# Flamingo block on one core: sums of the feed-forward weight moved from the attention stage to the projections, its splits moved to the last slots of the attention, and the additions of the feed-forward reordered

**Profile.** How to read it: one execution, slowest core, us unless ns; L and a number is a source line. 1 busy time by engine, 2 the same in 40 slices (tenths; PEclk the granted TensorE clock), 3 DMA queues, 4 the chain that set the end, 5 groups by cost and what they waited for, 6 DMA issues and landing times.

```text
span 1701.9 us, 34151 instructions
## 1 busy us (share of the span) xinstructions
PE 1632.1 (96%) x10948; PEld 1396.7 (82%) x10948; DVE 1067.5 (63%) x1978; ACT 782.3 (46%) x2729; POOL 776.8 (46%) x603
## 2 busy tenths in 40 slices
PE   6899999999999999999999999998987999999998
PEld 6899999999999977777777777776765777777776
DVE  7554444444443566666666666677777677776775
ACT  4122222222222677777777777766752323333232
POOL 4131112111321455555555555544447766767666
PEclk9999999999999999999999999999999999999999
DMA  7755665556556866655555555777641212122121
GB/s 265 229 189 162 207 198 173 160 184 209 174 172 164 265 161 156 156 162 159 149 148 148 148 148 148 207 216 206 201 170 50 99 49 99 63 85 99 49 99 50
DMA packets 158802, 262.78 MB, mean 154 GB/s; under 512 B 18369, under 2 KB 106305, under 8 KB 158242
## 3 DMA queue, kind: packets, MB, share of 16 engines
q1 hardware_dynamic: 158754, 262.17, 51.8%
HBM read 178.20 MB, written 83.92 MB: 154 GB/s over the span
## 4 chain that ended last, share of the span: by engine, by line
PE 72%; DVE 10%; POOL 7%; issue 6%; ACT 3%; DMA 2%; SPq 1%; POOLq 0%; DVEq 0%; ACTq 0%
PE bank L664 30%; PE bank L723 18%; PE bank L802 8%; PE bank L688 6%; PE bank L677 5%; PE bank L704 3%; POOL x L1576 3%; DVE a_op_lo L1357 3%; POOL a_full L1562 3%; ACT probs L926 1%; DVE row_max L1225 1%; DMA queries<-q_ring_lo 1%; DVE stats L1324 1%; ACT x_full L987 1%; DVE w_block L1086 0%
## 5 line engine op out<-in xcount | busy, mean ns | idle before, releaser
L926 ACT ACTIVATE probs<-bank,neg_max 128x128 f32<-128x128 f32 x1024 | 362.8, 367 | 192.3 <-DVE neg_max L1228 192.0
L1512 POOL TENSOR_TENSOR probs<-probs,inv_sum 128x512 f32<-128x512 f32 x256 | 267.7, 1046 | 355.8 <-DVE inv_sum L1234 355.8
L664 PE MATMUL bank<-xT_hi,wq_hi 128*128 128x256 f32 x1024 | 292.6, 286 | 8.9 <-DVE q_ring_lo L1119 5.3
L664 PE MATMUL bank<-xT_lo,wq_hi 128*128 128x256 f32 x1024 | 291.2, 284 | 0.0
L664 PE MATMUL bank<-xT_hi,wq_lo 128*128 128x256 f32 x1024 | 291.2, 284 | 0.0
L1490 POOL TENSOR_TENSOR cT_lo<-cT_raw,cT_hi 128x1024 fp32r<-128x1024 f32 x31 | 93.1, 3015 | 337.4 <-ACT cT_hi L878 337.4
L1225 DVE TENSOR_REDUCE row_max<-bank 128x4 f32<-128x512 f32 x256 | 175.6, 686 | 91.4 <-PE bank L677 91.3
L903 ACT ACTIVATE q_ring_hi<-bank,bq_col 128x256 fp32r<-128x256 f32 x128 | 60.7, 475 | 327.5 <-PE bank L664 319.4
L926 ACT ACTIVATION_READ_ACCUMULATOR probs<-bank,neg_max 128x1 f32 x1024 | 208.4, 204 | 0.0
L664 PEld LDWEIGHTS bank<-xT_hi,wq_hi 128*128 128x128 f32 x1024 | 198.1, 193 | 9.6 <-DVE q_ring_lo L1119 5.5
L802 PE MATMUL bank<-w_op_hi,a_op_hi 128*128 128x512 f32 x448 | 180.4, 403 | 19.7 <-DVE a_op_lo L1357 11.3
(11 more groups left out here) (122 smaller groups left out, 3587.8 us busy)
## 6 DMA issues: line engine op xcount, KB each, us to landing
q_stack<-queries SPq DMA_DIRECT2D x96, 512.0 KB, 6.9
cT_raw<-in_ctx SPq DMA_DIRECT2D x32, 512.0 KB, 6.4
x_nat<-in_x SPq DMA_DIRECT2D x32, 512.0 KB, 6.8
raw_x<-in_x_t SPq DMA_DIRECT2D x32, 512.0 KB, 6.8
queries<-q_ring_hi SPq DMA_DIRECT2D x64, 256.0 KB, 2.6
queries<-q_ring_lo SPq DMA_DIRECT2D x64, 256.0 KB, 3.2
raw_x<-in_x SPq DMA_DIRECT2D x32, 512.0 KB, 8.7
attended<-x_out SPq DMA_DIRECT2D x32, 512.0 KB, 8.0
```

The source lines that it names most:

```text
L664: mm = nc.tensor.matmul(out, weights, data, start=(r == 0), stop=(r == GROUP_MM - 1))
L926: ins = nc.scalar.activation(m.probs[s % 4][:, j, :], m.score_ps[s % 2][:, j * P:(j + 1) * P], ACT.Exp, bias=m.neg_max[:, s, j:j + 1], sca ...
L1512: nc.gpsimd.tensor_tensor(m.probs[s % 4][:, :, :], m.probs[s % 4][:, :, :], m.inv_sum[:, s, :].unsqueeze(2).broadcast_to([P, GROUPS, P]), ...
```

**Starting point.**

| | before |
|---|---|
| median of 3 runs | 1705.43 us (1704.84 to 1707.18) |
| profiled execution, time | 1703.7 us |
| profiled execution, span | 1701.9 us |
| PE (TensorE matmul) busy | 1632.1 us, 96% |
| DVE (VectorE) busy | 1067.5 us, 63% |
| ACT (ScalarE) busy | 782.3 us, 46% |
| POOL (GpSimd) busy | 776.8 us, 46% |
| mean granted TensorE clock | 0.993 of full speed |

**Computes.**

```python
def reference(x, ctx, g_xattn, g_ffn, Wq, bq, Wk, bk, Wv, bv, Wo, bo, weight, bias, lora_A, lora_B, starts):
    def attention(q, c):              # 32 query heads, 8 key/value heads, head size 32
        Q, K, V = q @ Wq + bq, c @ Wk + bk, c @ Wv + bv
        ...
        w = softmax(einsum('bhgqd,bhkd->bhgqk', Q, K) / sqrt(32))
        return einsum('bhgqk,bhkd->bhgqd', w, V) @ Wo + bo
    def ffn(x):                       # weight 1024 x 1024, three adapters of rank 16, one per batch at most
        y = einsum('bsd,od->bso', x, weight) + bias
        return y + (x @ A[adapter].T) @ B[adapter].T
    x = x + tanh(g_xattn) * attention(layernorm(x), ctx)
    return x + tanh(g_ffn) * ffn(layernorm(x))
```

**Change tried.**

- The weight's blocks are loaded, summed and stored in projection pairs 11 to 14 (`BLOCK_LOADS`, `SUMS_MADE`, `SUMS_STORED`), with the blocks kept at 156 to 188 KB. The projection loop is unrolled from pair 11 on, and the attention loop is rolled up to step 29.
- Nothing of the weight is split before attention step 32. A11, S1, A12 and S4 are split in that step, one half of S4 at the start of the feed-forward on VectorE. The order of the splits is A11, S1, A12, ...
- The adapters' second matrix (`lb`) is loaded in step 30 and split at the start of the feed-forward, in one VectorE subtraction over 128 rows where there were one over 64 and a multiplication over the other 64.
- In the feed-forward VectorE makes the low part of S3 before the statistics of the next pair, and those of S1, S2 and S4 between the outputs. GpSimd makes the first three additions before the inverse deviation of the next pair, and the block sums of the next pair's S1 and S2 before the last two additions.

```diff
@@ -34,3 +34,3 @@
 
-BLOCKS_FROM = 24
+BLOCKS_FROM = 11
 GROUP_MM = KC * TERMS
@@ -146,3 +146,3 @@
         self.w_block = {block: home(f"w_block{block[0]}{block[1]}", [P, KC // 2, HALF], F32, at * KB)
-                        for block, at in (((0, 1), 92), ((0, 0), 100), ((1, 1), 108), ((1, 0), 116))}
+                        for block, at in (((0, 1), 156), ((0, 0), 164), ((1, 1), 172), ((1, 0), 180))}
         self.a_op, self.a_full = [], []
@@ -286,5 +286,6 @@
     body(Step(0))
-    with engine.Fori(0, PAIRS - 3) as loop:
+    with engine.Fori(0, BLOCKS_FROM - 1) as loop:
         body(Step(1, loop))
-    body(Step(PAIRS - 2))
+    for n in range(BLOCKS_FROM, PAIRS - 1):
+        body(Step(n))
     for s in range(FIRST_Q):
@@ -296,6 +297,6 @@
     body(Step(1))
-    with engine.Fori(0, BLOCKS_FROM // 2 - 1) as loop:
+    with engine.Fori(0, 14) as loop:
         body(Step(2, loop, 2))
         body(Step(3, loop, 2))
-    for n in range(BLOCKS_FROM, BATCHES + 1):
+    for n in range(30, BATCHES + 1):
         body(Step(n))
@@ -333,3 +334,3 @@
 
-WF_ORDER = (A11, A12, S1, S4, S3, S2, A22)
+WF_ORDER = (A11, S1, A12, S4, S3, S2, A22)
 WF_SUMS = (S3, S1, S2, A22)
@@ -347,3 +348,11 @@
     n = WF_ORDER.index(o)
-    return (sems[0], 2 * n + h + 1) if n < 2 else (sems[1], n - 1) if h else (sems[0], n + 3)
+    return (sems[0], h + 1) if n == 0 else (sems[1], n) if h else (sems[0], n + 2)
+
+
+
+BLOCK_LOADS = {(BLOCKS_FROM, 1): 0, (BLOCKS_FROM, 7): 1, (BLOCKS_FROM + 1, 1): 2, (BLOCKS_FROM + 1, 7): 3}
+SUMS_MADE = {(BLOCKS_FROM + 1, 2): (S3, 0), (BLOCKS_FROM + 1, 3): (S3, 1), (BLOCKS_FROM + 1, 10): (S1, 0),
+             (BLOCKS_FROM + 1, 11): (S1, 1), (BLOCKS_FROM + 2, 1): (S2, 0), (BLOCKS_FROM + 2, 2): (S2, 1),
+             (BLOCKS_FROM + 2, 3): (A22, 0), (BLOCKS_FROM + 2, 10): (A22, 1)}
+SUMS_STORED = {(BLOCKS_FROM + 2, 1): 0, (BLOCKS_FROM + 2, 7): 1, (BLOCKS_FROM + 3, 1): 2, (BLOCKS_FROM + 3, 7): 3}
 
@@ -468,3 +477,9 @@
                     spread_moments(i + 2, b)
+        if i.const() and (i.n, s) in BLOCK_LOADS:
+            load_block(BLOCK_LOADS[i.n, s])
+        if i.const() and (i.n, s) in SUMS_STORED:
+            store_sum(SUMS_STORED[i.n, s])
         if i.at(PAIRS - 2) and s == 11:
+            for n in range(4):
+                sp.wait_ge(g.wf_sum_stored[n], DMA)
             load_q_stack(Step(0))
@@ -558,8 +573,3 @@
             sp.dma_start(m.la[:, :, :], args["lora_a_t"].rearrange("(k p) r -> p k r", p=P)).then_inc(g.la_loaded, DMA)
-        for n in range(4):
-            if a.at(BLOCKS_FROM + n):
-                load_block(n)
-            if a.at(BLOCKS_FROM + 3 + n):
-                store_sum(n)
-        if a.at(BLOCKS_FROM + 4):
+        if a.at(BATCHES - 2):
             sp.wait_ge(g.lb_zeroed, 1)
@@ -568,8 +578,4 @@
                 sp.dma_start(m.lb_raw[rows, :], src).then_inc(g.lb_loaded, DMA)
-        if a.at(BATCHES - 2):
-            for n in range(3):
-                sp.wait_ge(g.wf_sum_stored[n], DMA)
             load_wf(A11)
         if a.at(BATCHES - 1):
-            sp.wait_ge(g.wf_sum_stored[3], DMA)
             load_wf(A12)
@@ -812,3 +818,3 @@
         if i.at(0) and q == 0:
-            pe.wait_ge(g.lb_lo, 2)
+            pe.wait_ge(g.lb_lo, 1)
         need(pe, g.u_lo, i.n * 2 + b + 1)
@@ -960,17 +966,8 @@
                 split_wo(6 + s)
-            if a.at(BLOCKS_FROM + 5) and s == 3:
-                act.wait_ge(g.lb_loaded, 3 * DMA)
-                nc.scalar.activation(m.lb_hi[:, :], m.lb_raw[:, :], ACT.Copy).then_inc(g.lb_hi, 1)
-            if a.at(BATCHES - 2) and s in (5, 7):
-                split_wf(A11, s // 2 - 2)
-            if a.at(BATCHES - 1):
-                if s in (2, 4):
-                    split_wf(A12, s // 2 - 1)
-                if s == 6:
-                    split_wf(S1, 0)
             if a.at(BATCHES):
-                if s == 0:
-                    split_wf(S1, 1)
-                if s in (4, 5):
-                    split_wf(S4, s - 4)
+                if s in (1, 2):
+                    split_wf(A11, s - 1)
+                if s in (3, 4, 5):
+                    for h in range(2):
+                        split_wf((S1, A12, S4)[s - 3], h)
                 if s >= 6:
@@ -1023,2 +1020,4 @@
             turned_high(i, A22)
+            act.wait_ge(g.lb_loaded, 3 * DMA)
+            nc.scalar.activation(m.lb_hi[:, :], m.lb_raw[:, :], ACT.Copy).then_inc(g.lb_hi, 1)
             for o in SUMS:
@@ -1184,2 +1183,4 @@
             variance(i + 2, 1)
+        if i.const() and (i.n, s) in SUMS_MADE:
+            wf_sum(*SUMS_MADE[i.n, s])
         if i.at(0) and s == 11:
@@ -1286,20 +1287,2 @@
                     split_wo(6)
-            for n in range(4):
-                if a.at(BLOCKS_FROM + 2 + n) and s in (2, 6):
-                    wf_sum(WF_SUMS[n], s // 4)
-            if a.at(BLOCKS_FROM + 5) and s == 4:
-                dve.wait_ge(g.lb_hi, 1)
-                nc.vector.tensor_scalar(m.lb_lo[LO_ROW:P, :], m.lb_hi[LO_ROW:P, :], 0.0, None, ALU.mult).then_inc(g.lb_lo, 1)
-                nc.vector.tensor_tensor(m.lb_lo[0:LO_ROW, :], m.lb_raw[0:LO_ROW, :], m.lb_hi[0:LO_ROW, :],
-                                        ALU.subtract).then_inc(g.lb_lo, 1)
-                dve.wait_ge(g.lb_lo, 2)
-            if a.at(BATCHES - 2) and s == 6:
-                split_wf(A11, 0)
-            if a.at(BATCHES - 1):
-                if s == 0:
-                    split_wf(A11, 1)
-                if s in (3, 5):
-                    split_wf(A12, s // 2 - 1)
-                if s == 7:
-                    split_wf(S1, 0)
             if a.at(BATCHES):
@@ -1309,2 +1292,8 @@
                     norm(Step(0), s // 4)
+                if s in (2, 3):
+                    split_wf(A11, s - 2)
+                if s == 4:
+                    split_wf(S1, 0)
+                if s == 5:
+                    split_wf(A12, 0)
                 if s == 7:
@@ -1312,3 +1301,2 @@
                     a_low(Step(0), A12)
-                    split_wf(S4, 0)
                     attended(Step(BATCHES - 1), 1)
@@ -1405,2 +1393,6 @@
                 sum_low(i, o)
+            split_wf(S4, 0)
+            dve.wait_ge(g.lb_hi, 1)
+            nc.vector.tensor_tensor(m.lb_lo[:, :], m.lb_raw[:, :], m.lb_hi[:, :], ALU.subtract).then_inc(g.lb_lo, 1)
+        sum_low(i, S3)
         row_stats2(i + 1, 0)
@@ -1410,3 +1402,2 @@
         norm(i + 1, 0)
-        sum_low(i, S3)
         if i.at(0):
@@ -1423,7 +1414,9 @@
         second_sum(i)
-        for q in range(1, 4):
-            outputs(i, q)
+        outputs(i, 1)
         a_low(i + 1, A22)
-        for o in (S1, S2, S4):
-            sum_low(i + 1, o)
+        sum_low(i + 1, S1)
+        outputs(i, 2)
+        outputs(i, 3)
+        sum_low(i + 1, S2)
+        sum_low(i + 1, S4)
 
@@ -1533,7 +1526,8 @@
                 split_wo(5 + s)
-            if a.at(BLOCKS_FROM) and s == 1:
+            if a.at(BATCHES - 2) and s == 1:
+                pool.wait_ge(g.projected, ALL_GROUPS)
                 nc.gpsimd.memset(m.lb_raw[:, :], 0.0).then_inc(g.lb_zeroed, 1)
             if a.at(BATCHES):
-                if s == 2:
-                    split_wf(S1)
+                if s in (3, 5):
+                    split_wf((S1, A12)[s // 2 - 1])
                 if s in (1, 4):
@@ -1581,6 +1575,5 @@
                 operand_sum(i, o)
+        for n in range(3):
+            add_part(i, n)
         inverse_std2(i + 1, 0)
-        add_part(i, 0)
-        add_part(i, 1)
-        add_part(i, 2)
         if i.at(0):
@@ -1594,6 +1587,9 @@
             split_wf(A22)
-        for n in range(5, 8):
-            add_part(i, n)
-        for o in SUMS:
-            operand_sum(i + 1, o)
+        add_part(i, 5)
+        operand_sum(i + 1, S1)
+        operand_sum(i + 1, S2)
+        add_part(i, 6)
+        add_part(i, 7)
+        operand_sum(i + 1, S4)
+        operand_sum(i + 1, S3)
 
```

**Predicted.** The prediction took TensorE to bound all three stages. Attention -12, transition +4, projections +1 and steady feed-forward -9 summed to -16 us, hence 1689 us, 8 times in 10 between 1679 and 1701.

**After the run.** New time over old: 0.9836, so faster.

| | before | after |
|---|---|---|
| median | 1705.47 us (4 runs) | 1678.14 us (4 runs, 1675.69 to 1679.03) |
| ratio | | 0.9836, 95% interval 0.9819 to 0.9853 |
| profiled execution, span | 1701.9 us | 1676.7 us |
| PE busy | 1632.1 us, 96% | 1627.2 us, 97% |
| DVE busy | 1067.5 us, 63% | 1040.6 us, 62% |

The kernel is 27.3 us faster. VectorE's busy time fell by 27 us although it has only two instructions fewer: the multiplication of the adapters' split (0.9 us) and one half split of A12 (1.2 us when undisturbed), which GpSimd now makes.

A forecast was written before the change was run, and what follows sets the result against it.

The forecast's parts named there:

- I expect 0.6 us a pair back: Steady feed-forward: of 1.24 us a pair that TensorE waits, 0.6 us comes back, 9 us in 15 pairs.
- That S3's low part would delay what stands behind it: Steady feed-forward: S3's low part leaves TensorE's path but now delays the normalised rows; counted within the 0.6 us a pair.
- About 12 of the 14 us come back: Attention: moving VectorE's sums to the projections and splits to step 32 recovers about 12 of 14 us TensorE lost.
- the forecast's three matmul counts: Attention: TensorE issues 234, 202 and 231 matmuls in three disturbed stretches, against 252 in 40 us undisturbed; 89 fewer, 14 us.
- The transition at 4 us longer: Step 32 and the feed-forward's start: added splits and the adapters' subtraction land where VectorE is busy, costing 4 us.
- where 1 was said: Projections: the extra work of the weight's block sums moved there costs 1 us.

**Why the prediction had the direction and not the size.**

The forecast was 1689 us, within 1679 to 1701, and the kernel took 1678.14: faster, as said, but by 27.3 us and not by 16.

**What made the kernel faster, above all, is one reordering on GpSimd.** Making the first three additions of a pair before GpSimd waits for the next pair's variance, in the kernel before and with nothing else changed, took it from 1704.62 to 1682.01 us: 22.6 us, where the whole change won 27.3. In the old order the variance is ready late, so GpSimd stands idle and then makes three additions exactly while VectorE writes the next pair's normalised rows and the low part of S3, one of the seven operands of the pair's product. The kernel before, one pair, VectorE and then GpSimd (start us, us, what, idle before and who ended it):

```profile
1394.38 1.67 DVE L1339 TENSOR_SCALAR x_row<-x,mean_var,rstd 128x1024 f32<-128x1024 f32 x1 [0.84 <-POOL rstd L1549]
1395.97 1.75 DVE L1357 TENSOR_TENSOR a_op_lo<-a_full,a_op_hi 128x512 fp32r<-128x512 f32 x1
```

```profile
1393.69 0.55 POOL L1549 TENSOR_TENSOR rstd<-var_eps,minus_half 128x1 f32<-128x1 f32 x1 [6.11 <-DVE var_eps L1336]
1394.21 4.67 POOL L1576 TENSOR_TENSOR x<-x,parts 128x512 f32<-128x512 f32 x3
```

The kernel after, the same rows of VectorE, and GpSimd's additions, which are over before they start:

```profile
1407.49 0.81 DVE L1327 TENSOR_SCALAR x_row<-x,mean_var,rstd 128x1024 f32<-128x1024 f32 x1 [0.84 <-POOL rstd L1543]
```

```profile
1401.29 4.01 POOL L1570 TENSOR_TENSOR x<-x,parts 128x512 f32<-128x512 f32 x3 [1.38 <-ACT parts L1015]
1406.81 0.55 POOL L1543 TENSOR_TENSOR rstd<-var_eps,minus_half 128x1 f32<-128x1 f32 x1 [1.50 <-DVE var_eps L1324]
```

The rows take 0.81 us instead of 1.67. With that reordering alone S3's low part also takes 0.69 us instead of 1.75:

```profile
1388.68 0.69 DVE L1357 TENSOR_TENSOR a_op_lo<-a_full,a_op_hi 128x512 fp32r<-128x512 f32 x1
```

The rows start 0.84 us after the variance in either order, so it is their length that changed, not their start: 1.9 us leave the chain on which TensorE waited, and the pair got 1.37 us shorter. Not every instruction is stretched: the two statistics of one input each that stood behind, at 1397.65 us, took 1.27 us beside the same additions, as they do without them. The Trainium skill, "SBUF — State Buffer", section "Who interferes with whom", has this as a rule: VectorE in a 2-port mode, or with two SBUF inputs against a GpSimd instruction that reads SBUF, contends with GpSimd for a shared pair of ports, and in the 2-port mode the one that issued first blocks the other for a whole instruction. These rows agree in kind: the single-input rows double from 0.81 to 1.67 us, the two-input subtraction grows from 0.69 to 1.75. No row names the mode in which they ran.

**The step that failed: "I expect 0.6 us a pair back".** The steady pair took 25.47 us instead of 26.57, 1.10 back; over the 15 pairs that makes, with the first two, 18.6 us where 9 were forecast. The prediction counted two of the reorderings by the waits that each would end, let S3's low part take back some of it, and gave GpSimd's early additions no part in the steady pairs, only in the transition. In truth these carry it. The sign of it was in the trace before, where the normalised rows take 1.67 us in one half of a pair and 0.81 us in the other for the same shape; the prediction went by TensorE's waits alone. By undoing or doing parts (the left column's first row and the right one's are made from the kernel before, the others from the kernel after; the three reorderings made in the kernel before gave 25.475 us a pair, the same as in the kernel after):

| a steady pair, us | three additions first | behind the variance |
|---|---|---|
| nothing else reordered | 25.20 | 26.57 (before) |
| next pair's sums early | 24.89 | not tried |
| sums early, and S3's low part before the rows | 25.47 (after) | 26.34 |
| S3's low part before the rows only | 25.59 | not tried |

**That S3's low part would delay what stands behind it was right, and it is a loss.** With only that part put back the kernel took 1669.83 us, 8.3 us less than the kernel after, and TensorE's waits were gone from the steady pairs. In the kernel after S3's low part stands before the adapters' operand, and TensorE waits for that 0.3 us in every pair; the pair as a whole is 0.58 us longer, and where the other 0.28 lie was not traced.

**"About 12 of the 14 us come back" in the attention was right.** It was 13.4 us, to about 2 us: with the attention unchanged the same stretch took 682.4, 683.2 and 684.4 us in three traces. (The third of the forecast's three matmul counts, 231, is that of the weight loads; the matmuls are 232, so 88 fewer and still 14 us.) The sums of the weight, moved alone, shortened steps 26 to 29 by 5.8 us and the kernel from 1704.98 to 1698.80 us. The adapters' split, moved alone, shortened step 29 by 5.3 us, but the kernel only to 1702.81 us, since the two steps behind it grew by 1.0 and 3.6 us, the second with some 6 us of TensorE at the lower clock in it. That its gain lasts in the whole change fits with the splits of A11, A12 and S1 having left those steps too; moving the splits alone was not tried. The 3.3 us of that subtraction look like a collision of the same kind as above: GpSimd's addition of the bias ran from 1185.89 to 1188.73 us, and the subtraction began at 1186.52.

```profile
1186.52 3.29 DVE L1293 TENSOR_TENSOR lb_lo<-lb_raw,lb_hi 64x1024 fp32r<-64x1024 f32 x1
```

```profile
1185.89 2.84 POOL L1523 TENSOR_TENSOR raw_x<-raw_x,bo_row 128x1024 f32<-128x1024 f32 x1
```

**"The transition at 4 us longer" came out at 2.1, as a sum of two larger terms, so that its nearness is partly luck.** From the last scores to the first pair it is 6.4 us longer. The transposes of the pair's second batch wait for A11's low part, which stands behind two splits in VectorE's queue; TensorE is idle for 7.7 us, and then works on at the lower clock. The kernel after, TensorE, start us, us, what (the first is the transposes, the others single matmuls of A11):

```profile
1251.99 1.94 PE L765 MATMUL bank<-ident,x_row 128*128 128x128 f32 x8 [7.70 <-DVE a_op_lo L1335]
1255.00 0.63 PE L808 MATMUL bank<-w_op_hi,a_op_hi 128*128 128x512 f32 x1
...
1257.20 0.39 PE L808 MATMUL bank<-w_op_hi,a_op_hi 128*128 128x512 f32 x1
```

The same collision stands here too. While GpSimd makes its two half splits, VectorE's normalised rows take 2.85 us instead of 0.81, and its two half splits 4.49 instead of the 2.35 that two take at 1274.64 us in the same trace; that is 4.2 us of the chain for which TensorE waits:

```profile
1243.32 2.85 DVE L1327 TENSOR_SCALAR x_row<-x,mean_var,rstd 128x1024 f32<-128x1024 f32 x1 [1.19 <-POOL rstd L1543]
1246.09 4.49 DVE L1090 TENSOR_TENSOR w_op_lo<-w_full,w_op_hi 128x1024 fp32r<-128x1024 f32 x2
```

```profile
1243.25 5.11 POOL L1477 TENSOR_TENSOR w_op_lo<-w_full,w_op_hi 128x1024 fp32r<-128x1024 f32 x2
```

The next two pairs give 4.3 us back, and the early additions alone, in the kernel before, gave 4.8 there. The projections took 0.6 us more where 1 was said, which is within the spread of their traces.

**The gains do not add.** The three reorderings alone gave 21.8 us, the sums alone 6.2, the adapters' split alone 2.2: 30.2 us, against 27.3 for all with the splits on top. The intervals of the single ratios are 2 to 3 us wide on either side, so that nothing is to be read from the remainder.

**What to carry to other kernels.**

Look in the trace for one VectorE instruction of one shape with two durations, and at what GpSimd does beside the longer one; moving GpSimd's work by 5 us within its own queue won 22.6 us here without taking anything away. An engine that waits in order for a late value while it has work that is ready should do that work first. And test the parts of a reordering singly: the whole was 27.3 us faster, and with one of its three moves left out 36 us.

**What the runs showed of the hardware.**

- VectorE's 128x1024 float32 subtract-and-multiply by per-row scalars takes 0.81 us, and 1.67 us beside GpSimd's additions of 128x512; with GpSimd's 128x1024 splits beside it, in the transition, up to 2.85 us.
- GpSimd pays as well: three additions beside VectorE took 4.67 us, against 4.01 in the new place.
- After 7.7 us of idling TensorE's 512-column matmuls start 0.43 us apart instead of 0.23, until about 1256.7 us; the granted clock from 1252 to 1256 us is 0.50, the lower of the two levels, 1.2 GHz where 2.4 is full. The same fall stood before at 1190 to 1200 us, behind 2.45 us of idling at the adapters' split (granted clock 0.66), and with that split moved alone at 1220 to 1240 us, behind 2.17 us (0.86).
- The fall is not certain: in the last attention step TensorE idled 1.72 us in the kernel before and kept the full clock (1.00 from 1220 to 1230 us), and idled 1.73 us at the same place with the feed-forward's three reorderings made alone, where the clock fell (0.83).
